# A four-layer recurrent block on one core: the output sum of layer 2 starts from a cleared bank, and the decay rows are requested ahead of the next tile's weights

## The chip, the cores and the metric

The kernel runs on one core of one Trainium2 chip. The time is device microseconds (us) of that core. Three runs of the kernel before gave 1266.14, 1263.33 and 1260.48 us, so its median is 1263.33 us. Engines are named as the profile names them: PE (matrix), PEld (the weight loads of PE), DVE (vector), ACT (scalar), POOL (GpSimd), SP (the engine that issues every DMA here).

## The reference, cut to what matters

Four layers each add `s * silu(f)` to x [2, 1024, 128]. The change is in layer 2, a selective state-space layer in its chunked form. For each of the 2 batches its 2048 inner channels go through this:

```python
gate, hBC, dt = split(x @ W_in.T + b_in)
h, B, C = split(silu(conv4(hBC)))            # causal convolution with 4 taps
# in chunks: Y_diag (inside a chunk) + Y_off (from the states of earlier chunks)
y = Y_diag + Y_off * exp(A_cum) + D * h
g = y * silu(gate)
g = g * rsqrt(mean(g * g) + EPS) * norm_w
s = g @ W_out.T + b_out                      # a sum over all 2048 channels
```

`exp(A_cum)` is one row of decays for each head; a tile of 128 channels has two heads. The last product sums over all channels, so the kernel adds it up tile by tile.

## The kernel before, in words

Layer 2 takes the 2048 channels in 16 tiles of 128 (CT = 16), for batch 0 and then batch 1: 32 steps, n = 0 to 31, with b = n // 16, t = n % 16 and u = n % 2. Each engine has its own program of these steps (L1296 PE, L1507 ACT, L1626 DVE, L1708 POOL), and SP has one loop (L1220). Order on an engine is the written order; engines meet at semaphores only. The work is software-pipelined: in step n PE projects tile n + 1, finishes tile n, and adds the output of tile n - 1 to the sum.

PE's step n, in its order: `project_h(n+1)` (L1234, which waits for the weights of tile n + 1 in `w_t[u1]`), `from_states(n)` (L1274), `project_gate(n+1)` (L1240), `within_chunks(n)` (L1282), `sum_out(n-1)` (L1292, two matmuls of 512 columns onto banks ACC = 6 and 7, which hold the running sum of a batch), `turn_h(n+1)` (L1260), `arguments` (L1251), `shares` (L1267), `arguments` (L1251).

The sum is started by its first tile: `sum_out` has `start=True` at t = 0 and adds afterwards. Between the batches ACT copies the sum of batch 0 out of the banks (L1520, in its step 16, after its work for tile 17) and signals `first_out`; PE's `sum_out(16)`, in step 17, waits for that.

SP issues three kinds of transfers in this loop, all on one queue (q1):

- T, the tile's weights: `load_tile(n+2)`, L1172, 195.5 KB into `w_t`. It waits for `hc` and `wo` of tile n, after which the buffer is free.
- R, the rows for the arguments: `load_rows(n+2)`, L1180 and L1183, three small ones (12, 6 and 6 KB).
- D, the decay rows: `load_decays(n+1)`, L1203, two broadcasts of 224 KB into `Y[(n+1) % 2]`. It waits for `outp >= n`, that is the end of `sum_out(n-1)` in PE's step n, since that product read the same buffer, and for `sqr`. Its reader is the DVE product L1636 in step n + 1, which is written into the same buffer.

In iteration n of SP's loop the order is T(n+2), R(n+2), D(n+1).

Of the kernel before, what the change touches and what calls it, by code (L numbers as in the profile page):

```python
# [12 lines left out]
P = 128  # L13
BATCH, SEQ = 2, 1024
T = BATCH * SEQ
BL = 512
# [18 lines left out]
CT = INTER // P  # L35
# [71 lines left out]
def build(nc, a, out, upto=4):  # L107

    ctx = ExitStack()
    with ctx:  # L110
        def sb(name, shape, dt=F32):
            return ctx.enter_context(nc.sbuf_tensor(name, shape, dt))
# [17 lines left out]
        ps = ctx.enter_context(nc.psum_tensor("ps", [P, 8, BL], F32))  # L130
# [7 lines left out]
        ones_n = sb("ones_n", [P, P])  # L138
        ones_1 = sb("ones_1", [P, P])
        upper = sb("upper", [P, P])  # L140
        fall = sb("fall", [P, P])
        parts_lo = sb("parts_lo", [2 * H2, T], BF16)
        LNDT = sb("lndt", [P, NT, H2])
        ident = sb("ident", [P, P])
        ident_b = sb("ident_b", [P, P], BF16)
        causal = sb("causal", [P, P])
        mask_q = sb("mask_q", [P, P], BF16)
        selectors = sb("sel", [P, H2, P], BF16)
        sel = selectors[0:96, :, :]
# [27 lines left out]
        wo_t = sb("wo_t", [P, 2, P])  # L177
# [7 lines left out]
        def blk(t, k):  # L185
            return t[:, k * BL:(k + 1) * BL]
# [11 lines left out]
        XN = slot(1)  # L198
# [971 lines left out]
        def l2_sync(sp):  # L1170
            def load_tile(n):
                sp.dma_start(w_t[:, n % 2, :], a["tile_w"][:, (n % CT) * TW:(n % CT + 1) * TW]).then_inc((m2["w_in0"], m2["w_in1"])[n % 2], 16)  # L1172

            def load_rows(n):

                b, t = divmod(n, CT)
                here = slice(b * SEQ, (b + 1) * SEQ)
                rows = (m2["rows0"], m2["rows1"])[n % 2]
                pair = arg_rows[H2 + 2 * t:H2 + 2 * t + 2, :, here].rearrange("h k (c l) -> (h k) c l", l=P)
                sp.dma_start(arg_w[ROW0:ROW0 + 6, n % 2, :, :], pair).then_inc(rows, 16)  # L1180
                for h in range(2):
                    r = ROW0 + 6 + 3 * h
                    sp.dma_start(arg_m[r:r + 3, n % 2, :, h, :], arg_rows[2 * t + h, :, here].rearrange("k (c l) -> k c l", l=P)).then_inc(rows, 16)  # L1183

            def store_rows(b):
                sp.wait_ge(m2["dve"], m2["parts"] + (b + 1) * NB // BATCH)
                here = slice(b * SEQ, (b + 1) * SEQ)
                for k in range(3):
                    sp.dma_start(arg_rows[:, k, here], split[k][:, here]).then_inc((m2["rows_out0"], m2["rows_out1"])[b], 16)

            def store_decays(b):
                sp.wait_ge(m2["sdo"], (b + 1) * NB // BATCH)
                here = slice(b * SEQ, (b + 1) * SEQ)
                sp.dma_start(sdo_rows[:, here], rtf[0:H2, here]).then_inc((m2["rows_out0"], m2["rows_out1"])[b], 16)

            def load_decays(n):

                b, t = divmod(n, CT)
                if n >= 2:
                    sp.wait_ge(m2["outp"], n - 1)  # L1200
                    sp.wait_ge(m2["sqr"], n - 1)
                for h in range(2):
                    sp.dma_start(Y[n % 2][h * P2:(h + 1) * P2, P:],  # L1203
                                 sdo_rows[2 * t + h:2 * t + h + 1, b * SEQ + P:(b + 1) * SEQ].to_broadcast([P2, SEQ - P])).then_inc(
                                     (m2["sdo_in0"], m2["sdo_in1"])[n % 2], 16)

            load_tile(0)
            load_tile(1)
            store_rows(0)
            store_decays(0)  # L1210
            sp.wait_ge(m2["rows_const"], 1)
            sp.wait_ge(m2["rows_out0"], 64)
            load_rows(0)
            load_rows(1)
            store_rows(1)
            store_decays(1)
            load_decays(0)
            load_decays(1)
            sp.wait_ge(m2["rows_out1"], 64)
            for n in range(CT * BATCH - 2):  # L1220
                sp.wait_ge(m2["hc"], n + 1)
                sp.wait_ge(m2["wo"], n + 1)
                load_tile(n + 2)
                sp.wait_ge(m2["arg"], 4 * n + 4)
                load_rows(n + 2)
                if n >= 1:
                    load_decays(n + 1)
            load_decays(CT * BATCH - 1)

        def l2_pe(pe):  # L1230
# [52 lines left out]
                                       lm[:, h, c, :], start=True, stop=True)  # L1283
                mm.then_inc(m2["ydiag"], 1)

            def sum_out(n, t, u):
                pe.wait_ge(m2["y"], n + 1)
                pe.wait_ge(m2["wo"], n + 1)
                if n == CT:
                    pe.wait_ge(m2["first_out"], 1)  # L1290
                for h in range(2):
                    mm = pe.matmul(ps[:, ACC + h, :], wo_t[:, u, :], Y[u][:, h * BL:(h + 1) * BL], start=(t == 0), stop=(t == LAST),  # L1292
                                   skip_group_check=True)
                mm.then_inc(m2["outp"], 1)

            def step(n, b, t, u):  # L1296
                m, u1 = n + 1, 1 - u
                more = m < CT * BATCH
                if more:
                    b1, t1 = divmod(m, CT)  # L1300
                    pe.wait_ge(m2["hdt"], 2 * n + 2)
                    pe.wait_ge(m2["hdd"], 2 * n + 2)
                    project_h(m, b1, u1)
                from_states(n, b, 0)
                from_states(n, b, 1)
                if more:
                    project_gate(m, b1, u1)
                within_chunks(n)
                if n >= 1:
                    sum_out(n - 1, (t - 1) % CT, u1)  # L1310
                if more:
                    turn_h(m, u1, 0)
                    pe.wait_ge(m2["yd"], n + 1)
                    arguments(m, u1, (0, 1))
                    turn_h(m, u1, 1)
                    pe.wait_ge(m2["ystar"], n + 1)
                    shares(m, b1, 0)
                    shares(m, b1, 1)
                    arguments(m, u1, (2, 3))

            def dt_and_logits(k):

# [63 lines left out]
            pe.wait_ge(m2["ystar"], CT * BATCH)  # L1386
            pe.wait_ge(m2["yd"], CT * BATCH)
            picked_pe(pe, f2, MID)
            sum_out(CT * BATCH - 1, LAST, LAST % 2)
            pe.wait_ge(m2["ss"], CT * BATCH)  # L1390
            for k in range(NB):
                if k >= 2:
# [594 lines left out]
        @block.gpsimd  # L1987
        def _(pool):
            own = Chain(pool, pool_own)
            pool.memset(ones_d[:, :], 1.0 / P)  # L1990
            pool.memset(eps_t[:, :], EPS)
            pool.memset(tiny[:, :], 1.0 / BIG)
            own(pool.memset(ident[:, :], 0.0))
            pool.affine_select(ident[:, :], ident[:, :], [[-1, P]], ALU.not_equal, 1.0, base=0,
                               channel_multiplier=1).then_inc(const["ready"], 1)

            for e in range(E):
                pool.memset(tie[:, :, e:e + 1], float(E - e))
            own(pool.memset(selr2[:, :, :], 0.0))
            for k in range(3):  # L2000
                ins = pool.affine_select(selr2[:, :, :], selr2[:, :, :], [[-1, E], [0, HE]], ALU.not_equal, 1.0,
                                         base=-E * (k + 1), channel_multiplier=1)
                if k == 2:
                    ins.then_inc(const["ready"], 1)
                    pool.wait_ge(const["ready"], 2)
                else:
                    own(ins)
            pool.memset(ones_n[:, :], 1.0 / INTER)
            pool.memset(ones_1[:, :], 1.0)
            for t in (ident_b, mask_q, sel):  # L2010
                pool.memset(t[:, :] if len(t.shape) == 2 else t[:, :, :], 0.0)
            own(pool.memset(upper[:, :], 1.0))
            pool.affine_select(ident_b[:, :], ident_b[:, :], [[-1, P]], ALU.not_equal, 1.0, base=0, channel_multiplier=1)

            pool.affine_select(upper[:, :], upper[:, :], [[1, P]], ALU.is_ge, 0.0, base=0, channel_multiplier=-1)
            pool.affine_select(mask_q[:, :], mask_q[:, :], [[-1, P]], ALU.is_ge, -BIG, base=0, channel_multiplier=1)

            for k in range(3):
                ins = pool.affine_select(sel[:, :, :], sel[:, :, :], [[-1, H2], [0, P]], ALU.not_equal, 1.0,
                                         base=-H2 * k, channel_multiplier=1)  # L2020
                if k == 2:
                    ins.then_inc(const["ready"], 1)
                else:
                    own(ins)
            l0_pool(pool, own)
            if upto >= 2:
                l1_pool(pool, own)
            if upto >= 3:
                l2_pool(pool, own)
# [120 lines left out]
```

## Time and profile before

| | us |
|---|---|
| median of three runs | 1263.33 |
| the profiled execution, its own time | 1266.14 |
| its span | 1264.4 |
| lies around the span | 1.7 |
| layer 2's 32 steps, in the span | about 657 to 1081 |
| one step in the steady stretch | 13.2 |

| engine | busy, us | share |
|---|---|---|
| PE | 1134.3 | 90% |
| PEld | 611.8 | 48% |
| DVE | 899.1 | 71% |
| ACT | 794.3 | 63% |
| POOL | 564.4 | 45% |

A busy share is an average over stages with different limits. What a change in layer 2 is worth is read from one of its steps: from the chain that sets the 13.2 us, and from the times at which SP's transfers are issued, land and are needed.

### The profile page before, as it was taken

What the parts mean: (1) busy time and instruction counts of PE and PEld (TensorE: products, weight loads), DVE (VectorE), ACT (ScalarE), POOL (GpSimd) and SP (SyncE); (2) the same over time, 40 slices, a digit from 0 to 9 for tenths busy, and PEclk for the clock granted to TensorE, in tenths of its full rate; (3) what the DMA queues carried; (4) which work ended last, traced back from release to release, by engine and by line L of the source; (5) the groups of instructions that cost most, each with busy time, mean ns of one, the idle gap of its engine ahead of it and who ended that gap; (6) DMA issues with size and microseconds to landing.
All of it is one profiled execution on the core that took longest, in us unless ns stands there. A gap on an engine that the chain in (4) does not pass through costs nothing.

```text
span 1264.4 us, 14530 instructions
## 1 busy us (share of the span) xinstructions
PE 1134.3 (90%) x4940; PEld 611.8 (48%) x4940; DVE 899.1 (71%) x1361; ACT 794.3 (63%) x1118; POOL 564.4 (45%) x308
## 2 busy tenths in 40 slices
PE   6788999999989999999768999999999999897887
PEld 1333344444334444444446666666666666222554
DVE  3666999999974545434589989899899998323454
ACT  4467667667542433323578888888988887435542
POOL 6002899898933846431004545545455455200000
PEclk8879999999999999999789999999999999798999
DMA  3000655555442211110021212112111111000000
GB/s 124 1 1 19 221 183 176 196 177 188 171 160 59 60 42 42 36 45 1 1 72 30 59 52 59 52 44 59 52 55 55 44 59 37 1 0 1 1 1 34
DMA packets 36807, 84.22 MB, mean 67 GB/s; under 512 B 7253, under 2 KB 13174, under 8 KB 36470
## 3 DMA queue, kind: packets, MB, share of 16 engines
q1 hardware_dynamic: 36734, 83.29, 20.9%
q8 instruction: 40, 0.66, 0.2%
q14 instruction: 33, 0.27, 0.1%
HBM read 80.72 MB, written 2.56 MB: 66 GB/s over the span
## 4 chain that ended last, share of the span: by engine, by line
PE 43%; DVE 29%; ACT 15%; issue 7%; POOL 5%; DMA 1%; DVEq 0%; SPq 0%; POOLq 0%; ACTq 0%
DVE work L1572 7%; DVE work L660 6%; PE ps L1010 4%; PE ps L1267 4%; PE ps L1234 4%; PE ps L1026 3%; PE ps L1018 3%; DVE yd L1633 3%; ACT work L1430 3%; ACT work L1425 3%; ACT ps L557 3%; POOL work L721 2%; DVE work L1636 2%; PE ps L441 2%; PE ps L1841 2%
## 5 line engine op out<-in xcount | busy, mean ns | idle before, releaser
L1706 POOL TENSOR_TENSOR ssum<-ssum,rs 128x1024 f32<-128x1024 f32 x32 | 75.8, 2369 | 192.9 <-DVE work L1572 190.6
L660 DVE TENSOR_TENSOR_SCAN work<-ps,work 128x1024 f32<-128x1024 f32 x64 | 146.6, 2291 | 8.3
L1572 DVE SCALAR_TENSOR_TENSOR work<-work,w_t 128x1024 f32<-128x1024 f32 x96 | 123.3, 1285 | 33.6 <-ACT work L1430 31.3
L441 PE MATMUL ps<-work,ident 128*128 128x512 f32 x256 | 121.7, 598 | 5.6 <-POOL work L721 5.4
L1000 POOL TENSOR_TENSOR work<-work,ssum 128x1024 f32<-128x1024 f32 x32 | 76.3, 2389 | 108.9 <-DVE work L1089 56.4
L557 ACT ACTIVATE ps<-work,A 128x1024 f32<-128x1024 f32 x64 | 71.6, 1118 | 72.4 <-DVE work L660 72.4
L1089 DVE TENSOR_TENSOR work<-work,ps 128x512 f32<-128x512 f32 x64 | 43.8, 687 | 99.9 <-PE ps L1018 99.8
L1068 ACT ACTIVATE work<-ps 128x512 f32<-128x512 f32 x64 | 38.1, 597 | 115.4 <-PE ps L1010 115.3
L721 POOL TENSOR_TENSOR work<-work 128x1024 f32<-128x1024 f32 x42 | 99.1, 2362 | 13.5 <-DVE work L660 13.5
L1714 POOL TENSOR_TENSOR yd<-yd,work 128x896 f32<-128x896 f32 x32 | 67.0, 2094 | 70.2 <-DVE work L1636 70.2
L1623 DVE SCALAR_TENSOR_TENSOR work<-ps,work 128x512 f32<-128x512 f32 x128 | 81.9, 682 | 0.0
L441 PEld LDWEIGHTS ps<-work,ident 128*128 128x128 f32 x256 | 47.2, 189 | 70.2 <-issue 51.1
L1613 DVE SCALAR_TENSOR_TENSOR work<-work,ps 128x64 f32<-128x64 f32 x384 | 79.0, 275 | 2.9
L657 DVE TENSOR_TENSOR work<-work,ps 128x1024 f32<-128x1024 f32 x64 | 76.7, 1198 | 1.2 <-PE ps L432 1.0
L1717 POOL TENSOR_TENSOR work<-yd,work 128x1024 f32<-128x1024 f32 x32 | 75.4, 2358 | 2.5
L1457 ACT ACTIVATE ps<-ps 128x512 f32<-128x512 f32 x128 | 68.6, 580 | 5.5 <-PE ps L1251 1.2
L1240 PE MATMUL ps<-work,w_t 128*128 128x512 f32 x128 | 62.2, 609 | 6.9 <-ACT work L1425 6.9
L1292 PE MATMUL ps<-work,wo_t 128*128 128x512 f32 x128 | 65.1, 632 | 2.6 <-POOL work L1717 2.6
L1282 PEld LDWEIGHTS ps<-work 128*64 128x64 f32 x1024 | 55.3, 137 | 23.8 <-issue 23.8
L1267 PE MATMUL ps<-work 128*128 128x128 f32 x448 | 57.6, 280 | 9.2 <-DVE work L1591 9.2
L1010 PE MATMUL ps<-work 128*128 128x512 f32 x128 | 63.6, 620 | 1.1 <-ACT work L1068 1.1
L1282 PE MATMUL ps<-work 128*64 128x128 f32 x1024 | 63.0, 276 | 0.1
(349 smaller groups left out, 2546.6 us busy)
## 6 DMA issues: line engine op xcount, KB each, us to landing
work<-bc_rows SPq DMA_DIRECT2D x42, 512.0 KB, 3.5
work<-sdo_rows SPq DMA_DIRECT2D x64, 224.0 KB, 3.6
yd<-bc_rows SPq DMA_DIRECT2D x22, 512.0 KB, 3.7
rs<-w_rows SPq DMA_DIRECT2D x32, 256.0 KB, 4.1
ssum<-share_rows SPq DMA_DIRECT2D x32, 256.0 KB, 3.2
w_t<-in_tile_w SPq DMA_DIRECT2D x32, 195.5 KB, 2.5
work<-in_w SPq DMA_DIRECT2D x1, 2048.0 KB, 7.9
shared<-in_f SPq DMA_DIRECT2D x3, 512.0 KB, 5.9
```

The costliest lines, as they stand in the source:

```text
L441: mm = pe.matmul(ps[:, YACC + h, :], ident[:, :], HS[u % 4][:, h * BL:(h + 1) * BL], start=(n == 0), stop=(n == DS - 1))
L557: act.activation(pair(DABANK), in_halves(DL[:, MI * b + m, :]), ACT.Exp, scale=A[:, m * DS + n:m * DS + n + 1]).then_inc(m0["decay"], 1)
L657: dve.tensor_tensor(h, DX[:, MI * b + m, :], flat_pair(BMM), ALU.mult).then_inc(m0["drive"], 1)
L660: dve.tensor_tensor_scan(h, flat_pair(DABANK), h, 0.0, ALU.mult, ALU.add).then_inc(m0["scan"], 1)
L721: pool.tensor_tensor(HS[u % 4], HS[u % 4], CB[u % 3], ALU.mult).then_inc(m0["state"], 1)
L1000: pool.tensor_tensor(hid[n % NH], hid[n % NH], share_bc[n % len(share_bc)].unsqueeze(1).to_broadcast([P, 2, BL]), ALU.mult).then_inc(f1["w ...
L1010: pe.matmul(ps[:, GATE_BANK[m], :], W["w13"][:, c:c + P], blk(XN, k), start=True, stop=True).then_inc(f1["gate"], 1)
L1267: mm = pe.matmul(four(MID + k)[:, c % 4, :], BT[:, b * TB + c, :], HDD[:, c * P:(c + 1) * P], start=True, stop=True)
L1282: mm = pe.matmul(four(BACK + c // 4)[h * P2:(h + 1) * P2, c % 4, :], HDT[:, c * P + h * P2:c * P + (h + 1) * P2], lm[:, h, c, :], start=Tr ...
L1572: c = dve.scalar_tensor_tensor(HC[u], HP[:, tap:tap + SEQ], par(u, "taps", tap), HC[u], ALU.mult, ALU.add)
L1613: part = dve.scalar_tensor_tensor(ST[:, c, cols], ST[:, c - 1, cols], CDEC[:, b * TB + c, 2 * t + h:2 * t + h + 1], four(MID + k)[:, c % 4 ...
L1623: dve.scalar_tensor_tensor(lm[:, :, 2 * q:2 * q + 2, :].rearrange("p h c l -> p h (c l)"), by_head(q), BIG, g, ALU.min, ALU.mult).then_inc ...
```

## The change

There are two edits.

The sum no longer starts with its first tile. A tensor `zero` (128 x 128) is set to zero by POOL at the start of the kernel. A new `clear_sum` multiplies it with blocks of XN into both banks, with `start=True`: two matmuls of 512 columns, at the end of PE's steps 0 and 16. Every `sum_out` then adds, without conditions. The wait for `first_out` moves from `sum_out(16)` in step 17 to `clear_sum` at the end of step 16.

In SP's loop the decay rows D(n+1) come first in the iteration, ahead of T(n+2) and R(n+2).

```diff
+        zero = sb("zero", [P, P])
...
             for n in range(CT * BATCH - 2):
+                if n >= 1:
+                    load_decays(n + 1)
                 sp.wait_ge(m2["hc"], n + 1)
                 sp.wait_ge(m2["wo"], n + 1)
                 load_tile(n + 2)
                 sp.wait_ge(m2["arg"], 4 * n + 4)
                 load_rows(n + 2)
-                if n >= 1:
-                    load_decays(n + 1)
             load_decays(CT * BATCH - 1)
...
-            def sum_out(n, t, u):
+            def sum_out(n, u):
                 pe.wait_ge(m2["y"], n + 1)
                 pe.wait_ge(m2["wo"], n + 1)
-                if n == CT:
-                    pe.wait_ge(m2["first_out"], 1)
                 for h in range(2):
-                    mm = pe.matmul(ps[:, ACC + h, :], wo_t[:, u, :], Y[u][:, h * BL:(h + 1) * BL], start=(t == 0), stop=(t == LAST),
+                    mm = pe.matmul(ps[:, ACC + h, :], wo_t[:, u, :], Y[u][:, h * BL:(h + 1) * BL], start=False, stop=False,
                                    skip_group_check=True)
                 mm.then_inc(m2["outp"], 1)
+
+            def clear_sum():
+                for h in range(2):
+                    pe.matmul(ps[:, ACC + h, :], zero[:, :], blk(XN, h), start=True, stop=False, skip_group_check=True)
...
                     arguments(m, u1, (2, 3))
+                if t == 0:
+                    if b > 0:
+                        pe.wait_ge(m2["first_out"], 1)
+                    clear_sum()
...
-            for t in (ident_b, mask_q, sel):
+            for t in (ident_b, mask_q, zero, sel):
                 pool.memset(t[:, :] if len(t.shape) == 2 else t[:, :, :], 0.0)
```

On SP, from the fourth transfer group of the loop on, before (`w_t` is T, `spent` and `sel` are R, `work<-sdo_rows` is D; the waits are semaphores):

```order
L1172 DMA w_t<-in_tile_w 128x391 [waits m2_wo,m2_hc]
L1180 DMA spent<-arg_rows 6x1024 [waits m2_arg]
L1183 DMA sel<-arg_rows 3x8x128 x2
L1203 DMA work<-sdo_rows 64x896 [waits m2_sqr,m2_outp]
L1203 DMA work<-sdo_rows 64x896
L1172 DMA w_t<-in_tile_w 128x391 [waits m2_wo,m2_hc]
```

And the same iteration of the changed kernel, whose line numbers are one higher:

```order
L1204 DMA work<-sdo_rows 64x896 [waits m2_sqr,m2_outp]
L1204 DMA work<-sdo_rows 64x896
L1173 DMA w_t<-in_tile_w 128x391 [waits m2_wo,m2_hc]
L1181 DMA spent<-arg_rows 6x1024 [waits m2_arg]
L1184 DMA sel<-arg_rows 3x8x128 x2
```

T(n+2) stood ahead of D(n+1), with waits of its own. Now it stands behind D(n+1), and so behind D's wait for `outp` and `sqr`.

On PE, at the end of step 16 and the start of step 17, before:

```order
L1251 MATMUL ps<-sel,spent 128x2x128 [waits m2_M]
L1251 MATMUL ps<-sel,spent 128x2x128
L1234 MATMUL ps<-work,w_t 128x512 [waits m2_w_in0,m2_hdd,m2_hdt]
L1234 MATMUL ps<-work,w_t 128x512
```

and of the changed kernel:

```order
L1252 MATMUL ps<-sel,spent 128x2x128 [waits m2_M]
L1252 MATMUL ps<-sel,spent 128x2x128
L1297 MATMUL ps<-work,zero 128x512 [waits m2_first_out]
L1297 MATMUL ps<-work,zero 128x512
L1235 MATMUL ps<-work,w_t 128x512 [waits m2_w_in0,m2_hdd,m2_hdt]
L1235 MATMUL ps<-work,w_t 128x512
```

The two clearing matmuls and the wait for ACT's copies stand ahead of the next tile's projection. In step 0 the same two matmuls stand there without the wait.

## Rows read from the trace of the kernel before

**Rows 1.** The costs by stretch: busy us of each engine, PEclk the granted clock.
```profile
656.00:670.00 14.00, 10.71 (x85) 7.93 (x84) 12.81 (x25) 10.91 (x15) 0.24 (x1) 1.00 0.06 17
683.00:1053.00 370.00, 352.83 (x2467) 240.98 (x2465) 337.18 (x645) 327.56 (x424) 190.00 (x86) 1.00 0.18 53
```

**Rows 2.** The chain of waits over one step: start us, us, what.
```profile
762.75 1.80 PE ps L1267 x14
764.55 0.44 PE ps L1251 x4
764.99 1.75 PE ps L1234 x4
766.76 1.12 ACT work L1425
767.91 1.16 ACT work L1430
769.09 1.30 DVE work L1572
...
772.93 1.27 DVE yd L1633
774.21 1.00 DVE work L1636
775.21 0.61 DVE work L1591
...
775.95 0.35 PE ps L1267
```

**Rows 3.** The timeline around SP's issues in that step and the next.
```profile
764.83 1.90 PE L1234 MATMUL ps<-work,w_t 128*128 128x512 f32 x4
766.25 0.36 SPq L1172 DMA_DIRECT2D w_t<-in_tile_w  x1
...
771.83 1.98 PE L1292 MATMUL ps<-work,wo_t 128*128 128x512 f32 x4
773.84 1.09 SPq L1203 DMA_DIRECT2D work<-sdo_rows  x2
...
777.94 0.30 PEld L1234 LDWEIGHTS ps<-work,w_t 128*128 128x128 f32 x2
...
787.33 1.08 DVE L1636 TENSOR_TENSOR work<-work,ps 128x896 f32<-128x896 f32 x1
```

**Rows 4.** Time from issue to landing, of T (all 32) and D (all 64), then of the first and the second D issued at 773.84.
```profile
DMA to landing us min/median/max: 2.4/2.5/4.0
...
DMA to landing us min/median/max: 3.3/3.6/4.3
...
work<-sdo_rows SPq DMA_DIRECT2D x1, 224.0 KB, 3.3
...
work<-sdo_rows SPq DMA_DIRECT2D x1, 224.0 KB, 3.8
```

**Rows 5.** Transfers queued behind others at 553.67: SP's issues, and their time to landing.
```profile
553.67 0.32 SPq L992 DMA_DIRECT2D ssum<-share_rows  x1
554.03 0.91 SPq L1172 DMA_DIRECT2D w_t<-in_tile_w  x2
...
ssum<-share_rows SPq DMA_DIRECT2D x1, 256.0 KB, 3.7
...
DMA to landing us min/median/max: 3.9/4.0/4.0
```

**Rows 6.** DMA share and GB/s (last two columns) while T moves, then D.
```profile
767.20:768.80 1.60, 1.60 (x12) 1.30 (x11) 0.89 (x2) 1.57 (x2) 0.00 (x0) 1.00 0.53 138
775.00:776.00 1.00, 0.74 (x8) 0.53 (x5) 1.00 (x3) 0.99 (x3) 1.00 (x2) 1.00 0.62 226
776.00:777.60 1.60, 1.60 (x15) 1.59 (x16) 1.60 (x4) 1.47 (x4) 1.52 (x2) 1.00 0.45 146
```

**Rows 7.** The timeline at the end of step 16: PE's projection, ACT's copies, ACT's next work.
```profile
883.62 1.90 PE L1234 MATMUL ps<-work,w_t 128*128 128x512 f32 x4
884.58 0.40 ACT L1463 ACTIVATE wo_t<-w_t 128x128 f32<-128x128 f32 x1
884.87 1.08 ACT L1520 ACTIVATE work<-ps 128x512 f32<-128x512 f32 x2
...
885.83 1.14 ACT L1425 ACTIVATE work<-ps,w_t 128x1024 f32<-128x1024 f32 x1
```

**Rows 8.** The timeline of POOL at the start, and of PE in step 0.
```profile
5.71 0.22 POOL L2011 MEMSET mask_q<- 128x128 bf16 x1
...
63.08 0.39 POOL L689 PARTITION_ALL_REDUCE gam<-gam  x1 [40.34 <-DVE gam L592]
...
668.57 0.66 PE L1260 MATMUL ps<-ident,work 128*128 128x128 f32 x4 [2.26 <-ACT work L1438]
```

More of the change, by code:

```diff
@@ L1309, in step @@
                 if n >= 1:
-                    sum_out(n - 1, (t - 1) % CT, u1)
+                    sum_out(n - 1, u1)
                 if more:
@@ L1388, in l2_pe @@
             picked_pe(pe, f2, MID)
-            sum_out(CT * BATCH - 1, LAST, LAST % 2)
+            sum_out(CT * BATCH - 1, LAST % 2)
             pe.wait_ge(m2["ss"], CT * BATCH)
```

## The prediction, made before the changed kernel was run

> **What bounds the kernel now.** I read the page first (PE busy for 90% of the span), then the busy time by stretch, then the chain of waits over one step, and last the timeline with SP's issues in it. In layer 2 PE is busy for 352.83 of 370 us at a granted clock of 1.00, the upper of its two levels [rows 1]. That looks like a PE bound, but the chain says more. One step takes 13.2 us (the first matmul of L1267 at 762.75, and again at 775.95), and the chain passes through PE, ACT and DVE in turn: L1267, L1251, the projection L1234 of the next tile, ACT's L1425 and L1430, the convolution L1572, L1633, L1636, L1591, and L1267 again [rows 2]. Gaps on it are hundredths of a microsecond up to the hand-over at L1572. So whatever delays L1234 delays the step by the same amount. L1234 is just where both edits arrive: one queues matmuls ahead of it, the other delays the weights it reads.
>
> **Edit 1, the cleared sum.** It adds two matmul calls of 512 columns, each recorded as two instructions like L1234, at the end of steps 0 and 16. Four such instructions take 1.75 us on the chain [rows 2]. In step 0 they stand right in front of L1234, with nothing to hide them: +1.75 us.
>
> In step 16 there is a wait as well. ACT finishes the two copies at 884.87 + 1.08 = 885.95, and PE would have begun L1234 at 883.62 [rows 7]. Clearing then ends at 885.95 + 1.75 = 887.70, and L1234 starts there. L1425 starts 766.76 - 764.83 = 1.93 us after L1234's start [rows 2, 3], hence at 889.63 in place of 885.83 [rows 7]: +3.80 us. Queued behind this wait is PE's whole next step, and ACT and DVE wait for L1234 through L1425. The bounds are 1.75 us (the wait hidden) and 4.1 us (all of 887.70 - 883.62). Nothing comes back for the wait taken away from `sum_out(16)`: it was issued in step 17, some 7 us after the copies, and had long been satisfied. With or without `start`, a matmul of that form moves the same columns, so I take zero for it. The memset of `zero` costs some 0.2 us on POOL, as that of `mask_q` does, and 40.34 us of POOL idle time follow before its first work for layer 0: zero [rows 8]. Edit 1 together: 1.75 + 3.80 = 5.55 us, between 3.5 and 5.9.
>
> **Edit 2, the order on SP.** What D gains is nothing. D(n+1) already had to wait for `outp`, which comes with the end of `sum_out` (L1292, 771.83 + 1.98 = 773.81), and it was issued at 773.84, 0.03 us later. T and R had been issued 7 us before [rows 3]. Putting D first can't make it earlier. Nor is it needed earlier: it lands by about 778.2 and DVE's product wants it at 787.33, 9 us later [rows 3, 4].
>
> What T loses is 8.7 us. It was issued at 766.25 and landed 2.5 us later, at 768.75; PE wanted it at 777.94 [rows 3, 4]. So it had 9.2 us of slack. Now it is issued after D: 773.84 + 1.09 (two issues) + about 0.05 = 774.98. Alone on the queue, it would land at 774.98 + 2.5 = 777.48, which is 0.46 us early and would cost nothing. But it isn't alone: 448 KB of D have been put on the same queue just ahead of it.
>
> How long it then takes is what the trace before doesn't show in this place, so it is bounded. Of the two D's the first lands at 773.84 + 3.3 = 777.14, the second, issued at about 774.4, at 778.2 [rows 4]: 1.06 us apart though issued 0.55 us apart, so they do queue for the engines. While T is moving, it fills 0.53 of the DMA engines for 1.6 us, 0.85 us of all of them; at 776.0, about when T's first packet could move (0.95 us after issue, as 767.20 is after 766.25), D still has 0.45 x 1.6 = 0.72 us of them to do [rows 3, 6]. The nearest case in kind is at 553.67: a broadcast of 256 KB, then two T's behind it. They land at 557.4, 557.9 and about 558.5, so each T 0.55 us behind the one ahead of it, 3.9 to 4.0 us after its own issue [rows 5]. That gives 774.98 + 4.0 = 778.98, or 778.2 + 0.55 = 778.75; with the spacing of the two D's it is 778.2 + 1.06 = 779.26. Against 777.94, T is late by 0.8 to 1.3 us. I take 1.05 us, by the 4.0 row. The ends of what is possible are 0 (2.5 us to landing) and 1.9 us (the second D at the longest landing of 4.3 us, plus 1.06).
>
> The Trainium skill's page "DMA: Bandwidth & Descriptors", section "Queues, rings and completion order", states that the descriptors of one queue are taken in ring order on each DMA engine, and that the write to a semaphore lands only after every earlier write of that engine. By this T can't be signalled before D's last write, about 778.2, so it speaks against the free case; the 3.9 and 4.0 us of the T's at 554 agree with it [rows 5]. By the rule's minimum alone, T late by 0.26 us, the sum would be 28 x 0.26 + 5.55 = 12.8 us.
>
> This repeats. PE's projection, from its start to the end of `sum_out`, takes 773.81 - 764.83 = 8.98 us, then SP's 1.17, then the landing: a loop of 10.15 us plus the time to landing. It beats the 13.2 us step once a landing takes over about 3.0 us. With 4.0 the step is 14.25 us, and no slack is built up from step to step. T(n+2) is behind D(n+1) for n = 1 to 29, 29 projections; that of tile 18 is hidden, as PE is held 4.1 us by the clearing just before it. So 28 x 1.05 = 29.4 us. R is late too, by some 9 us, but is wanted only by L1251 in the next step, about 10 us after T.
>
> **Sum.** 5.55 + 29.4 = 34.95 us on the profiled execution's 1266.14 gives 1301.1. That execution is the slowest of the three, 2.8 us over the median of 1263.33; on the median the sum gives 1298.3 us, and that is my number (1298).
>
> **The rivals.**
>
> A. The transfers overlap. T's packets fill what D leaves free (D uses 0.62 of the engines, then 0.45 [rows 6]) and it lands within 3.0 us of its issue. That is the point from which it decides: below it SP's new order costs nothing, and only the clearing is left: 1263.33 + 5.55 = 1268.9 us, 0.44% over, which is no change that can be measured (0.5% is about what this kernel's measurement can tell). For it: T's 2.5 us alone. Against it: the row of T's at 554 and the spacing of the D's. 7%.
>
> B. T is late by little, 0.1 to 0.5 us: its landing is tied to the last packet of D, 778.2, and its own data has moved by then. 28 x 0.26 + 5.55 makes 1276 us; up to 1283 with 0.5. For it: at 776.0 D's remaining share is small. The skill's rule named above gives this as the least. 11%.
>
> C. T is late by over 1.5 us, as slow D landings (4.3) or the small R transfers add up, or PE's longer idle pieces bring its clock to the lower level for a time: from 1263.33 + 5.55 + 28 x 1.5 = 1311 up to 1322 at 1.9 us. Against the clock: PE held the upper level through an idle of 2.26 us in step 0 [rows 1, 8], and the new ones are about 1 us in each step, and once 2.2 us. 6%.
>
> D. The change makes it faster. It would take a wait for D on the path. DVE's product L1636 shows none, and D has 9 us of slack. 1%.
>
> **How the numbers follow.** The forecast, T late by 0.5 to 1.5 us (1283 to 1311 us), has 75%. Slower by over 0.5% (above 1269.6) is the forecast with B and C: 92%. Within 0.5% is A: 7%. Faster: 1%. For 8 in 10 the range is 1280 to 1310 us: it leaves out A and the lower part of B below, C above.
>
> **What would show each step right or wrong.** In the changed kernel's timeline T's issue should stand right behind D's, about 1.1 us after the end of `sum_out`. The time to landing of T should be near 4 us instead of 2.5. The waits should have a new row: PE or PEld at the projection, waiting for the DMA into `w_t`, 28 times, about 1 us each. The steps should be 14.2 to 14.3 us. In step 16 the clearing matmuls should be seen waiting 2.2 us for L1520. D's landing and L1636 should be unchanged. If steps are still 13.2 us and T lands in 3 us or less, A holds; if they are over 14.7 us, C.

## The result and the profile after

The changed kernel takes 1300.66 us (median of 4 runs, 1299.1 to 1303.68); the kernel before, timed beside it, 1261.95 us. The ratio is 1.0304, with a 95% interval of 1.0270 to 1.0338: 3% slower. The forecast was 1298, with a range of 1280 to 1310. The growth is 38.7 us, the sum of the prediction had 34.95.

The profiled execution of the changed kernel took 1303.84 us, with a span of 1302.1, 37.7 more than before. First the chain that ended last, by engine and by line, from its page:

```profile
PE 53%; DVE 16%; ACT 9%; DMA 9%; issue 5%; POOL 5%; SPq 2%; POOLq 0%; DVEq 0%; ACTq 0%
DMA w_t<-in_tile_w 9%; DVE work L661 6%; PE ps L1235 5%; PE ps L1011 4%; PE ps L1291 4%; PE ps L1283 4%; PE ps L1241 4%; PE ps L1275 3%; PE ps L1027 3%; PE ps L1019 3%; POOL work L722 3%; ACT ps L558 2%; SPq L1204 2%; PE ps L442 2%; PE ps L1848 2%
```

The load of T, which was no entry of this list before, is now its first. DVE fell from 29% to 16%: the chain no longer goes from the convolution through DVE's products to the next projection, but from `sum_out` over SP (SPq L1204, the issue of D) and the landing of T. The chain over one step in order of time (start us, us, what):

```profile
777.52 1.96 PE ps L1235 x4
...
784.65 1.93 PE ps L1291 x4
...
786.60 0.45 SPq L1204
...
787.09 0.60 SPq L1204
...
787.79 4.31 DMA w_t<-in_tile_w
792.10 0.14 issue
792.24 1.95 PE ps L1235 x4
```

It is a new loop, and the old one waits for it.

The waits of the changed kernel in layer 2 (waiter, what it waited for: us in total, times, longest us):

```profile
PE ps L1235 <- DMA w_t<-in_tile_w: 27.4, 28, 2.2
...
ACT work L1432 <- PE ps L1235: 57.7, 31, 4.1
```

The first row did not exist before: 28 waits of PE for T. Of the second kind there were 17.4 us in 30 times before, 0.6 us a step; now it is 1.9 us a step, downstream of the same delay. One step, from the timeline (start us, us, engine, line):

```profile
792.24 1.95 PE L1235 MATMUL ps<-work,w_t 128*128 128x512 f32 x4 [1.29 <-DMA w_t<-in_tile_w]
...
799.30 1.98 PE L1291 MATMUL ps<-work,wo_t 128*128 128x512 f32 x4
...
801.31 1.09 SPq L1204 DMA_DIRECT2D work<-sdo_rows  x2
...
802.50 0.54 SPq L1173 DMA_DIRECT2D w_t<-in_tile_w  x1
```

These answer to [rows 3]. From the projection's start to the end of `sum_out` it is 9.04 us (8.98 before); D is issued 0.03 us later, T 1.22 us after `sum_out`'s end. The next projection starts at 806.43. Times from issue to landing, of T and of D:

```profile
DMA to landing us min/median/max: 2.6/3.9/5.2
...
DMA to landing us min/median/max: 3.3/3.8/4.8
```

T's median went from 2.5 to 3.9 us, D's from 3.6 to 3.8 [rows 4]. From T's landing to the projection's start another 0.14 us pass (the last piece but one of the chain above). Adding up: 9.04 + 1.22 + 3.9 + 0.14 = 14.3 us, and the median of the 28 late steps is 14.3.

The end of step 16, where the sum is cleared for the second batch:

```profile
906.35 1.09 ACT L1527 ACTIVATE work<-ps 128x512 f32<-128x512 f32 x2
...
907.49 1.98 PE L1297 MATMUL ps<-work,zero 128*128 128x512 f32 x4 [2.22 <-ACT work L1527]
909.31 1.88 PE L1235 MATMUL ps<-work,w_t 128*128 128x512 f32 x4
...
911.23 1.11 ACT L1432 ACTIVATE work<-ps,w_t 128x1024 f32<-128x1024 f32 x1 [3.79 <-PE ps L1235]
```

PE idles 2.22 us for ACT's copies, clears, and only then projects; it has no wait for T here. This answers to [rows 7].

Last, the starts of the projections of tile 1 and tile 31, before and after; their distance holds the 30 steps between:

```profile
659.22 1.05 PE L1234 MATMUL ps<-work,w_t 128*128 128x512 f32 x2
...
1055.50 1.90 PE L1234 MATMUL ps<-work,w_t 128*128 128x512 f32 x4
```

```profile
658.77 1.48 PE L1235 MATMUL ps<-work,w_t 128*128 128x512 f32 x3
...
1095.34 1.95 PE L1235 MATMUL ps<-work,w_t 128*128 128x512 f32 x4 [0.63 <-DMA w_t<-in_tile_w]
```

396.28 us became 436.57, 40.29 more. The span grew by 2.6 less: layer 2 began 0.5 us earlier, and what follows the last projection took 206.8 in place of 208.9 us. Everything gained or lost outside these steps is of that size, and differs from run to run. So the experiments are read by this distance, one number of each profile, beside the timed ratio.

### The profile page after: what moved, and what is told of

The parts are those of the page before. It is cut to its first block, busy times and chain, and to the rows that moved or that the text cites. A ratio compares the mean times of both kernels' runs of the same rounds, so it can differ in the third digit from the quotient of the medians.

```text
span 1302.1 us, 14547 instructions
## 1 busy us (share of the span) xinstructions
PE 1140.8 (88%) x4948; PEld 612.7 (47%) x4948; DVE 899.1 (69%) x1361; ACT 794.8 (61%) x1118; POOL 564.1 (43%) x309
## 4 chain that ended last, share of the span: by engine, by line
PE 53%; DVE 16%; ACT 9%; DMA 9%; issue 5%; POOL 5%; SPq 2%; POOLq 0%; DVEq 0%; ACTq 0%
DMA w_t<-in_tile_w 9%; DVE work L661 6%; PE ps L1235 5%; PE ps L1011 4%; PE ps L1291 4%; PE ps L1283 4%; PE ps L1241 4%; PE ps L1275 3%; PE ps L1027 3%; PE ps L1019 3%; POOL work L722 3%; ACT ps L558 2%; SPq L1204 2%; PE ps L442 2%; PE ps L1848 2%
## 5 line engine op out<-in xcount | busy, mean ns | idle before, releaser
L1235 PE MATMUL ps<-work,w_t 128*128 128x512 f32 x128 | 63.5, 619 | 27.4 <-DMA w_t<-in_tile_w 27.4
L1432 ACT ACTIVATE work<-ps,w_t 128x1024 f32<-128x1024 f32 x32 | 35.7, 1114 | 57.7 <-PE ps L1235 57.7
L1241 PE MATMUL ps<-work,w_t 128*128 128x512 f32 x128 | 62.1, 609 | 6.9 <-ACT work L1432 6.9
## 6 DMA issues: line engine op xcount, KB each, us to landing
w_t<-in_tile_w SPq DMA_DIRECT2D x32, 195.5 KB, 3.9
```

The lines of the kernel that those rows point to most:

```text
L1235: mm = pe.matmul(ps[:, FRONT + h, :], w_t[:, u, TCOL["h"]:TCOL["h"] + P], blk(XN, 2 * b + h), start=True, stop=True)
L1241: mm = pe.matmul(ps[:, FRONT + h, :], w_t[:, u, TCOL["gate"]:TCOL["gate"] + P], blk(XN, 2 * b + h), start=True, stop=True)
```

## The experiments

The theory: the new order makes T's weights land late, since T is now issued after `sum_out` and after D's two issues, and moves behind D's 448 KB; and the clearing costs its own 5.55 us. The rivals: the clearing disturbs the pipeline by more than its length; the wait alone makes T late; the number of transfers counts, not their data; PE is the bound.

**The order alone.** The kernel before, with `load_decays(n + 1)` moved to the head of SP's loop as in the change, and nothing else.

> The kernel before with SP's new order alone: D(n+1) issued ahead of T(n+2) and R(n+2), the sum started as before. Theory (T's weights land late behind D's data): 29 projections late, each by 1.05 to 1.25 us (the changed kernel's waits list 27.4 us in 28), so 30 to 36 us over the kernel before, 1292 to 1298 us, ratio 1.024 to 1.029. The tile after batch 0's last is late too, since no clearing covers it. Rival (the clearing and its wait disturb the pipeline by more than their own length): at most 20 us over, since the clearing would hold the rest.

Measured: ratio 1.0245 (1.0224 to 1.0266), 1295.36 against 1264.73 us. The waits, and T's row of the DMA issues:

```profile
PE ps L1234 <- DMA w_t<-in_tile_w: 27.3, 29, 1.8
...
w_t<-in_tile_w SPq DMA_DIRECT2D x32, 195.5 KB, 3.9
```

The distance is 429.64 us, 33.36 over before: 1.15 us for each of the 29 late projections. The order carries nearly all of the loss, and the rival that the clearing holds it has fallen.

**The clearing alone.** The changed kernel with SP's old order:

```diff
-                if n >= 1:
-                    load_decays(n + 1)
                 sp.wait_ge(m2["hc"], n + 1)
...
                 load_rows(n + 2)
+                if n >= 1:
+                    load_decays(n + 1)
```

> The changed kernel with SP's old order: T and R first, then D. Only the clearing of the sum is left. Theory: 1.75 us at the end of step 0 and 3.80 us at the end of step 16, 5.55 us together, 1267.5 us, ratio 1.0044; T lands 2.5 us after its issue and no projection waits for it. Rival (as for the run above): 15 us or more over.

Measured: ratio 1.0035 (1.0019 to 1.0051). The distance is 401.83 us, 5.55 over before, which is the number of the sum. The step with the first clearing took 14.93 in place of 13.21 us, 1.72 more; the two around the second took 17.40 + 13.18 where before they took 13.20 + 13.50, 3.88 more. T landed in 2.6 us in the median, and no wait for it is listed. The two parts alone add up to 33.36 + 5.55 = 38.9 us, and to 1.0245 + 0.0035 = 1.028; both together gave 40.3 and 1.030. As tile 18 is covered by the clearing, 1.15 less was due, so the whole was some 2.5 us over its parts in that profile; most of this is one event, shown further down.

**T late, but first.** The kernel before, with the waits of D put ahead of T, and D still last:

```diff
             for n in range(CT * BATCH - 2):
+                if n >= 1:
+                    sp.wait_ge(m2["outp"], n)
+                    sp.wait_ge(m2["sqr"], n)
                 sp.wait_ge(m2["hc"], n + 1)
```

> The kernel before, but T(n+2) waits for outp and sqr as it does behind D, and is then issued ahead of D: T, R, D. Its issue is as late as D's was, at 0.03 us after the end of sum_out, but no D stands in front of it. Theory (T is late because of D's issue time and D's data, not because of the wait): T lands 2.5 to 2.6 us after its issue, over 1.5 us before the projection needs it, steps stay at 13.2 us, ratio 1.000 (within 0.3%). Rival (the wait alone makes T late): ratio 1.02 or more.

Measured: ratio 0.9998 (0.9982 to 1.0014). Its timeline:

```profile
772.51 0.36 SPq L1172 DMA_DIRECT2D w_t<-in_tile_w  x1
...
773.99 1.09 SPq L1203 DMA_DIRECT2D work<-sdo_rows  x2
...
776.60 0.30 PEld L1237 LDWEIGHTS ps<-work,w_t 128*128 128x128 f32 x2
```

T is issued 0.03 us after `sum_out`'s end (770.50 + 1.98), 4.1 us before PE wants it, and lands in 2.6 us. The distance is 396.25 us, that of before. So of the 9.2 us of slack the wait takes 7.7, and that is free. The loss lies in what comes on top: D's issues (T issued 1.2 us later) and D's data (landing 1.3 us later) are 2.5 us, more than the 1.5 us left. The rival that the wait alone does it has fallen.

**How much stands ahead of T.** Four kernels change what is ahead of T, all with the sum as before. Half of D (32 of each head's 64 rows) and three quarters of it (48), with the issues and waits of the order alone; the line of the destination for 48 (the source's is changed likewise; the kernels leave out a part of the decay rows):

```diff
-                    sp.dma_start(Y[n % 2][h * P2:(h + 1) * P2, P:],
+                    sp.dma_start(Y[n % 2][h * P2:h * P2 + (48 if n >= 2 else P2), P:],
```

> SP's new order alone, with half of D's data: from tile 2 on each of its two transfers fills 32 of 64 partitions (the other half of the decay rows is left out). The number of issues and waits is the same. Theory (D's bytes ahead of T make it late): T lands 2.7 to 3.2 us after its issue in place of 3.9, the step is 13.2 to 13.4 us, 0 to 6 us over the kernel before, ratio 1.000 to 1.005. Rival (the number of transfers in the queue makes it late, not their size): T lands 3.9 us after its issue and the time is that of the order alone, ratio 1.024 or more.

> SP's new order alone, with 48 of 64 partitions in each D transfer (a quarter of the decay rows is left out). With half of D T landed 2.6 us after its issue, with all of it 3.9; a step turns longer than 13.2 us only where T takes over about 3.0 us to land. Theory (the size of D decides, and the loop's threshold is at 3.0 us): T lands 3.0 to 3.4 us after its issue, steps of 13.2 to 13.6 us, 0 to 12 us over the kernel before, ratio 1.000 to 1.009. Rival (a jump between the two forms, not the size): T at 2.6 us and ratio 1.000, or at 3.9 and 1.024.

D issued twice, the second time into a buffer of its own that nothing reads:

```diff
+                if 2 <= n:
+                    for h in range(2):
+                        sp.dma_start(scratch[h * P2:(h + 1) * P2, :],
+                                     sdo_rows[2 * t + h:2 * t + h + 1, b * SEQ + P:(b + 1) * SEQ].to_broadcast([P2, SEQ - P])).then_inc(done["stored"], 16)
```

> SP's new order alone, with D's two transfers issued a second time behind the first two, into a buffer that nothing reads, ahead of T. Theory (T is late by the issues and the data of whatever stands ahead of it in the queue): T is issued 1.1 to 1.2 us later than with D alone, and lands about 2.1 us later in all, so the step grows from 14.3 to 16.2 to 16.6 us: 29 x 3.2 = 90 us over the kernel before, 1345 to 1365 us. Rival (the queue has a fixed penalty once it is busy): only the later issue counts, 15.5 us a step, 65 us over.

And one of D's two transfers ahead of T, the other directly behind:

```diff
+                if n >= 1:
+                    load_decays(n + 1, (0,))
...
                 load_tile(n + 2)
+                if n >= 1:
+                    load_decays(n + 1, (1,))
```

> The kernel before with the order D's first transfer, T, D's second, R. T waits for outp, as in the changed kernel, but is issued 0.55 us after D's first issue and behind 224 KB, not 448. Theory: T lands 3.0 to 3.5 us after its issue, about 4.0 us after outp in place of 5.1, which is before PE needs it (4.2 us after outp): steps 13.2 to 13.3 us, ratio 1.000 to 1.003. Rival (any D ahead of T costs as much as two): 30 us over.

All of them beside the two above. "Issue" is T's issue after the end of `sum_out`, "landing" the median from issue to landing, both from the profile; "sum with 9.0" adds both to the 9.0 us from the projection to the end of `sum_out`; "step" is the distance over the 29 steps behind the first, by their number.

| ahead of T | issue, us | landing, us | sum with 9.0 | step, us | ratio (95%) |
|---|---|---|---|---|---|
| nothing (T late, but first) | 0.03 | 2.6 | 11.6 | 13.21 | 0.9998 (0.9982 to 1.0014) |
| D at half size, 224 KB | 0.9 | 2.6 | 12.5 | 13.21 | 0.9996 (0.9980 to 1.0012) |
| one D, 224 KB | 0.58 | 3.7 | 13.3 | 13.69 | 1.0101 (1.0060 to 1.0142) |
| D at three quarters, 336 KB | 0.9 | 3.4 | 13.3 | 13.51 | 1.0062 (1.0041 to 1.0083) |
| D, 448 KB | 1.2 | 3.9 | 14.1 | 14.36 | 1.0245 (1.0224 to 1.0266) |
| D twice, 896 KB | 2.5 | 4.8 | 16.3 | 17.96 | 1.1117 (1.1074 to 1.1161) |

The landing rows for half and three quarters of D, and of D twice (transfer, count, KB each, median us to landing):

```profile
work<-sdo_rows SPq DMA_DIRECT2D x60, 112.0 KB, 2.3
w_t<-in_tile_w SPq DMA_DIRECT2D x32, 195.5 KB, 2.6
```

```profile
work<-sdo_rows SPq DMA_DIRECT2D x60, 168.0 KB, 3.0
w_t<-in_tile_w SPq DMA_DIRECT2D x32, 195.5 KB, 3.4
```

```profile
scratch<-sdo_rows SPq DMA_DIRECT2D x60, 224.0 KB, 4.6
w_t<-in_tile_w SPq DMA_DIRECT2D x32, 195.5 KB, 4.8
```

The same number of transfers, the same waits, less data: T's landing goes 3.9, 3.4, 2.6 us, and D's two issues take 0.78 us in place of 1.09 in both smaller forms. So it is D's size, with 0.3 us of it in the issue. And the step follows the loop: where the sum of the fourth column is under 13.2 us nothing happens, above it the step is longer than the sum by 0.2 to 0.4 us. That rest is known too: 0.13 us or so from T's landing to the projection's start, and a mean landing above the median. With means (projection to `sum_out`, issue, landing, start) three quarters of D give 9.04 + 0.92 + 3.41 + 0.14 = 13.51, one D gives 9.04 + 0.59 + 3.92 + 0.14 = 13.69, and the order alone 9.04 + 1.22 + 3.96 + 0.13 = 14.35 us, the measured steps to 0.01. At half the data T lands as fast as with nothing ahead, although D is still on its way then: its second transfer lands about 1.9 us after T's issue.

Two rows miss. With one D ahead I expected no loss and T in 3.0 to 3.5 us; it took 3.4 to 4.9, and the ratio is 1.010. I had counted the bytes ahead of T and not that T was also issued sooner behind them, 0.55 us after D's own issue. That it meets in the queue what it is spared in data is my reading; no run separates the two. And D twice costs 17.96 us a step, where the landing explains 16.3. Each has a run of its own below.

**The second D out of the way.** As the run with one D ahead of T, but the order is D's first, T, R, D's second.

> As the run with one D ahead of T, but the second D is issued behind R in place of directly behind T: D's first transfer, T, R, D's second. In that run T took 3.4 to 4.9 us to land, median 3.7. Theory (data issued behind T slows it as well): with the second D about 1 us further off T lands steadily 3.4 to 3.5 us after its issue, 4.1 us after outp, before PE needs it, so steps stay at 13.2 us, ratio 1.000 to 1.003. Rival (the spread comes from the D ahead of T): T's landings as before, 3.4 to 4.9 us, ratio 1.010.

Measured: ratio 1.0069 (1.0047 to 1.0090), distance 406.49 us against 411.41. Of this difference 1.17 us lie in the first step, before any T is late: with one D ahead it took 14.38 us, as PE's clock fell there. The late steps are 13.56 against 13.69 us. T still took 3.4 to 4.5 us, with the same median of 3.7. My theory that the D behind T spreads its landings has fallen: without it they are as spread, for the most part. The intervals of the two ratios overlap, so a small effect is neither shown nor excluded, and what spreads the landings stays open. The spread has its price: landings pay from 13.2 - 9.04 - 0.58 - 0.13 = 3.45 us on. The median of 3.7 would cost 0.25 us a step; the mean of 3.81 costs 0.36, and that is what the steps show.

**D twice, with PE's idle filled.** In the run with D doubled, PE idles 3.4 us per step before the projection. Added there were three matmul calls on a zero weight, which leave the sum as it is:

```diff
+                    if n >= 2 and n not in (15, 16, 17):
+                        for k in range(3):
+                            pe.matmul(ps[:, ACC + k % 2, :], zero[:, :], blk(XN, k), start=False, stop=False, skip_group_check=True)
```

> The run with D doubled, with three matmul calls on a zero weight added to the sum's banks before PE waits for T (not in steps 0, 1 and 15 to 17): 2.6 us of PE work in each step that changes nothing in the sum. In the doubled run PE idled 3.4 us there, its mean granted clock was 0.86 to 0.95 in layer 2 and its steps 15.8 to 19.9 us, where issue and landing of T explain 16.3. Theory (PE's idle pieces bring the lower clock, and this is the rest of the time): with the idle filled the clock stays at 1.00, steps are 16.2 to 16.8 us, and the time falls from 1404 to 1350 to 1365 us, although PE has more to do. Rival (T or another transfer is late in a way not seen): 1404 us or more.

Measured: 1365.8 us (ratio 1.0811, 1.0778 to 1.0844) in place of 1404.41, at the upper end of what was expected. PE does 2.6 us more in each of 26 steps, and the kernel is 39 us faster. The busy time and clock of 400 us of layer 2, without and with the filling (busy us of PE, PEld, DVE, ACT, POOL, then PEclk, DMA share, GB/s):

```profile
700.00:1100.00 400.00, 315.58 (x1961) 207.99 (x1958) 272.30 (x525) 261.71 (x341) 153.87 (x69) 0.91 0.25 66
```

```profile
700.00:1100.00 400.00, 362.61 (x2217) 228.37 (x2216) 285.62 (x543) 277.77 (x356) 159.16 (x71) 0.99 0.27 67
```

A granted clock of 0.91 in the mean means that for a part of the time PE had 1.2 in place of 2.4 GHz. With its idle filled it has 0.99, and the steps are 16.80 us in the mean. The three longest that are left, 19.39, 18.69 and 18.53 us, are the ones whose projection came after an idle where no matmuls were added. The terms of the step say the same. Without filling they are 10.45 + 2.55 + 4.83 + 0.13 = 17.96 us in the mean, with it 9.25 + 2.52 + 4.90 + 0.13 = 16.80: issue and landing are as before, and PE's own stretch from the projection to the end of `sum_out`, 9.04 us at the full clock, had grown to 10.45. So the rest of the doubled run's time was the clock.

**The order alone, filled.** The same with one such call, 0.86 us, added to the order alone.

> SP's new order alone, with one matmul call on the zero weight in the same place (0.86 us of PE work in each of 27 steps). Theory (PE is idle there, waiting for T, 1.15 us a step): it costs nothing, 1290 to 1297 us, ratio 1.022 to 1.026. Rival (PE is the bound): 23 us more, ratio 1.043.

Measured: ratio 1.0245 (1.0214 to 1.0277), exactly that of the order alone. PE's waits for T shrink to what is left of its idle time:

```profile
PE ps L1235 <- DMA w_t<-in_tile_w: 8.4, 16, 1.2
```

The distance is 431.40 us, 1.8 over the order alone, and T's landings were 0.05 us longer in the mean, which makes 1.5 of it. 26 x 0.86 = 22 us of PE work cost nothing that can be measured: PE, the busiest engine by the page (88% of the changed kernel's span), isn't the bound in this order.

**The wait without the clearing.** The kernel before, with the wait for `first_out` at the end of step 16 in place of ahead of `sum_out(16)`:

```diff
                     arguments(m, u1, (2, 3))
+                if n == CT:
+                    pe.wait_ge(m2["first_out"], 1)
```

> The kernel before (old order on SP, the sum started by its first tile) with only the wait for first_out moved to the end of step 16. Theory: PE's projection of tile 18 starts at ACT's end of the copies, 2.3 us later than before, and 0.3 us of delay that the next step had goes away: 2.0 to 2.1 us in all, 1.75 less than the clearing with the wait cost there (3.9 us in the run with clearing alone). Rival (PE's wait is hidden, and the matmuls are the whole price): steps of 13.2 us and 13.5 us there, as before.

Measured in one profile: the distance is 399.74 us, 3.46 over before and not 2.05. Its timeline and, below, the busy time by stretch:

```profile
878.91 1.08 ACT L1520 ACTIVATE work<-ps 128x512 f32<-128x512 f32 x2
...
880.05 3.27 PE L1234 MATMUL ps<-work,w_t 128*128 128x512 f32 x4 [2.22 <-ACT work L1520]
...
880.00:882.00 2.00, 1.95 (x3) 0.94 (x4) 0.93 (x2) 0.00 (x0) 0.00 (x0) 0.65 0.42 112
882.00:884.00 2.00, 2.00 (x7) 1.22 (x6) 0.00 (x0) 0.64 (x1) 0.00 (x0) 0.50 0.00 0
```

PE waits 2.22 us for the copies, as in the changed kernel. But then its clock falls to the lower level (0.65 and 0.50 in the two stretches), and the projection takes 3.27 in place of 1.90 us. That is 1.37 us; without it 3.46 - 1.37 = 2.09 us are left, the 2.0 to 2.1 expected. The wait is real, so the rival has fallen. It is one profile: at the full clock the wait's price would be 2.09 us, and here it was 3.46. The clearing alone cost 3.88 us at this place, with the clock at 1.00 after the same idle.

## Why the prediction was right, and where a term was off

**Which loop bounds the step: right.** The projection was named as the place where both edits arrive, and there PE waits 28 times. `sum_out` to D is still 0.03 us, D's product gained nothing, and T's slack of 9.2 us was spent in the order worked out: 7.7 us by the wait, free, and the rest by issue and queue.

**The clearing: right to 0.1 us.** 1.72 us in step 0 and 3.88 us at step 16 (clearing alone), against 1.75 and 3.80; the wait for the copies is 2.22 us, foreseen as 2.2.

**T's delay: right in kind, 5 us too small.** The sum had 28 x 1.05 = 29.4 us. In the changed kernel it is 40.29 - 5.55 = 34.7 us, 1.24 each; in the order alone 1.15 each. The landing is not what was off: it was set to 4.0 us by the row of [rows 5], and is 3.9 us in the median, 3.97 in the mean. The other terms of the loop were each a little short. As the prediction writes it, the loop is 10.15 + 4.0 = 14.15 us; its 14.25 is 13.2 + 1.05, and leaves 0.10 us from landing to the projection, where 0.15 pass in the mean. T's issue comes 1.22 us after `sum_out` and not 1.17. The projection to the end of `sum_out` is 9.04 us, not 8.98, and 9.10 in the mean. Together: 9.10 + 1.22 + 3.97 + 0.15 = 14.44 us in the mean of the 28 steps. With these terms a landing begins to cost at 2.8 us, not 3.0; and the far end of T's delay, by the prediction's own terms, is 774.4 + 4.3 + 1.06 - 777.94 = 1.8 us, not 1.9.

That the 4.0 fits has a share of luck. In [rows 5] one broadcast of 256 KB stood ahead of the T's; here one D of 224 KB gives 3.7 us and two give 3.9.

The 9.10 holds a fall of the clock, which I had only as part of a rival. These rows of the changed kernel's timeline and stretches show it:

```profile
718.07 3.09 PE L1235 MATMUL ps<-work,w_t 128*128 128x512 f32 x4 [2.20 <-DMA w_t<-in_tile_w]
...
716.00:718.00 2.00, 0.00 (x0) 0.00 (x0) 1.91 (x10) 1.07 (x3) 1.63 (x1) 1.00 0.07 15
718.00:720.00 2.00, 1.93 (x3) 0.82 (x4) 0.97 (x2) 0.00 (x0) 0.00 (x0) 0.69 0.00 0
720.00:722.00 2.00, 2.00 (x7) 1.38 (x6) 0.00 (x0) 0.80 (x1) 0.00 (x0) 0.50 0.00 0
```

One T took 5.2 us to land, PE idled 2.20 us for it, and the clock fell to 0.50: the two steps there took 15.61 and 16.17 us, together 3.1 us more than two of 14.36. Of this 1.25 us are the late landing, in the first, and 1.8 the second step, where PE took 10.72 in place of 9.04 us to the end of `sum_out`. That covers the surplus of the whole over its parts. In 28 late steps of this profile it happened once, in the order alone never; how often it does in a run without a profile isn't known.

**The rule on queues.** The Trainium skill's page "DMA: Bandwidth & Descriptors", section "Queues, rings and completion order", has descriptors of a queue taken in ring order on each engine and the semaphore written after that engine's earlier writes. The rows agree: in 27 late steps of the changed kernel T landed after the second D each time, by 0.2 to 1.6 us, 0.5 in the median; the prediction had 0.55 as its lower case. T's landing follows what stands ahead of it on the queue, 2.6, 2.6, 3.4, 3.9 and 4.8 us for 0, 224 (D at half size), 336, 448 and 896 KB. By the rule's minimum, T 0.26 us late, the step would be 13.5 us. It is 14.3 with D whole: the second D lands about 4.6 us after the first one's issue (4.4 were counted), and T 0.5 us behind it. How much of that 0.5 us is T's own data isn't shown.

**The rivals.** Free overlap (A) is refuted: in the changed kernel T never landed under 3.6 us behind D. B's 0.1 to 0.5 us is what three quarters of D give (0.3 us a step). C's clock is real, and in the changed kernel cost some 1.8 us, not 14. But the reason given against it, that PE held the upper level through the idle of 2.26 us in step 0, was weak. The same idle stands in step 0 of all 13 profiles, and in two of them (half of D; one D ahead) the clock fell behind it and that step took 14.38 in place of 13.2 us. And the trace that the prediction was made from has a fall after 2.65 us of idle at the end of layer 2:

```profile
1081.02 1.22 PE L1292 MATMUL ps<-work,wo_t 128*128 128x512 f32 x1 [2.65 <-POOL work L1717]
...
1082.00:1084.00 2.00, 2.00 (x4) 0.67 (x2) 0.00 (x0) 1.98 (x3) 1.86 (x1) 0.50 0.00 0
```

That C stayed small is in part luck. D's gain did not come.

## What to carry to other kernels

A transfer has slack measured from its issue to its use; before it is moved behind another, subtract the wait it inherits, the issue time of what goes ahead, and the time that data needs on the queue. Here 9.2 us of slack looked ample, and 7.7 us of wait were indeed free, but the 1.5 us left were less than the 2.5 us for the issue and data of D, whose own reader had 9 us to spare. With the same wait and T issued ahead of D the ratio was 0.9998, behind it 1.0245: issue first the transfer that is wanted first. Work placed ahead of the instruction that the chain passes (the clearing in step 0) costs its full length, and a wait moved there costs too.

## What the runs showed of the hardware

- **Landing behind other data.** T's 195.5 KB land in the median 2.5 to 2.6 us after issue on an empty queue, 2.6 behind two transfers of 112 KB issued 0.9 us before, 3.4 behind 336 KB, 3.9 behind 448 KB and 4.8 behind 896 KB whose issue began 2.5 us before. A D transfer of 112 KB lands in 2.3 us, one of 224 KB in 3.6 to 3.8, and in 4.1 where T is issued between the two.
- **A short idle can cost the clock.** Of 17 idles of PE of 2.20 to 2.27 us in layer 2's steps, over 13 profiles, four were followed by the lower level: two in step 0, and those before the projections that took 3.27 and 3.09 in place of 1.90 us. Thirteen were not; among them those at the end of step 16 of the changed kernel and of the clearing alone, where the matmuls took their usual 1.98 us. After the idle of 2.65 us ahead of the last `sum_out` of layer 2 the clock fell in 10 of 13 profiles. What decides isn't shown by these runs.
- **More work, less time.** With idles of 3.4 us in each step the clock was 0.91 in the mean; 2.6 us of empty matmuls in 26 steps raised it to 0.99 and took 39 us off.
- **`start` costs nothing.** In the kernel before, `sum_out` took 1.98 us with `start=True` (step 17) and 1.98 us without (step 18).
